# Second attention: softmax sums as products on TensorE, the reciprocal on ACT, and the input rows on Pool

## The edit

The probabilities stay unnormalised. TensorE multiplies the turned probabilities not only by the values but also by a constant 0/1 matrix (`head_keys`), which gives each head's sum, repeated over its 8 columns, in PSUM (`sums_ps`). ACT takes Ln of it and then Exp of the negative, and DVE multiplies the attention output by that, in place of ACT's copy to `o_t`. The turning of the probabilities moves from the values step to the softmax step, one step earlier, with two buffers of `probs_t`; TensorE's product with the values moves to right behind the scores. Pool makes the input rows two tiles ahead, in two instructions, instead of DVE in one. ACT's Ln and Exp for the two normalisations become one pair over both.

```diff
+        def norm_b_2(eng, tensor_scalar, i):     # as norm_b, with rs_a for rs_b, slot 4 + (i + OUT_2) % 4
...
         def dve_second_attention(dve):
...
-                if i_rows is not None:
-                    dve.wait_ge((s.y0, s.y1, s.y2, s.y3)[i_rows // TPB], 16)
-                    nc.vector.scalar_tensor_tensor(base[:, i_rows, :], base[:, i_rows, :], coef[:, 0, i_rows:i_rows + 1],
-                                                   res[:, i_rows, :], ALU.mult, ALU.add).then_inc(s.base, 1)
...
-                i, = tiles(t, SOFTMAX_2)
-                if i is not None:
-                    dve.wait_ge(s.exp, seen + i + 1)
-                    nc.vector.tensor_reduce(rec[:, i % 2, 0, :], expd[i % 2].rearrange("p (h k) -> p h k", k=NKEY),
-                                            AX.X, ALU.add).then_inc(s.sum, 1)
...
-                    nc.vector.reciprocal(rec[:, i % 2, 1, :], rec[:, i % 2, 0, :]).then_inc(s.rec, 1)
...
                 i, = tiles(t, SCORES_2)
                 if i is not None:
                     dve.wait_ge(s.scores, seen_twice + i + 1)
                     nc.vector.tensor_reduce(mx[:, :].rearrange("p (g h) -> p g h", g=GROUPS), scores_ps, AX.X,
                                             ALU.max).then_inc(s.max, 1)
+                i_values, = tiles(t, VALUES_2)
+                if i_values is not None:
+                    dve.wait_ge(s.rec, seen + i_values + 1)
+                    nc.vector.tensor_tensor(o_t[:, :], o_ps, sums_r[:, 1, :], ALU.mult).then_inc(s.o_t, 1)
+                if i is not None:
                     dve.wait_ge(s.max, seen + i + 1)
...
         def act_second_attention(act):
...
+                i, = tiles(t, VALUES_2)
+                if i is not None:
+                    act.wait_ge(s.o, i + 1)
+                    nc.scalar.activation(sums_r[:, 0, :], sums_ps, ACT.Ln).then_inc(s.sum, 1)
+                    act.wait_ge(s.sum, seen + i + 1)
+                    if i >= 1:
+                        act.wait_ge(s.o_t, i)
+                    nc.scalar.activation(sums_r[:, 1, :], sums_r[:, 0, :], ACT.Exp, scale=-1.0).then_inc(s.rec, 1)
+                i, i_query = tiles(t, SOFTMAX_2, QUERY_2)
...
-                if i is not None:
-                    act.wait_ge(s.o, i + 1)
-                    nc.scalar.copy(o_t[:, :], o_ps).then_inc(s.o_t, 1)
...
+            def add_first_experts(i):
+                if i % TPB == 0:
+                    pool.wait_ge((s.y0, s.y1, s.y2, s.y3)[i // TPB], 16)
+                nc.gpsimd.tensor_scalar(base[:, i, :], base[:, i, :], coef[:, 0, i:i + 1], None, ALU.mult
+                                        ).then_inc(s.base, 1)
+                pool.wait_ge(s.base, 2 * i + 1)
+                nc.gpsimd.tensor_tensor(base[:, i, :], base[:, i, :], res[:, i, :], ALU.add).then_inc(s.base, 1)
+
+            for i in range(AHEAD):
+                add_first_experts(i)
             for t in STEPS_2:
+                if t + AHEAD < NT:
+                    add_first_experts(t + AHEAD)
...
-                i, = tiles(t, SOFTMAX_2)
-                if i is not None and i < NT - 1:
-                    pool.wait_ge(s.rec, seen + i + 1)
-                    probabilities(nc.gpsimd.tensor_tensor, L, i)
...
         def pe_second_attention(pe):
...
                     last.then_inc(s.scores, 1)
+                i, = tiles(t, VALUES_2)
+                if i is not None:
+                    pe.wait_ge(s.probs_t, seen_twice + (i + 1) * NC)
+                    if i >= 1:
+                        pe.wait_ge(s.o_t, i)
+                    for c in range(NC):
+                        for g in range(GROUPS):
+                            nc.tensor.matmul(ps[rows_of[g], 7, 0:P], value_blk[:, i // TPB, c, rows_of[g]],
+                                             probs_t[:, (i % 2 * NC + c) * GROUPS + g, :], start=(c == 0),
+                                             stop=(c == NC - 1))
+                    for c in range(NC):
+                        for g in range(GROUPS):
+                            last = nc.tensor.matmul(ps[rows_of[g], 7, P:2 * P], kc("head_keys")[:, rows_of[c]],
+                                                    probs_t[:, (i % 2 * NC + c) * GROUPS + g, :], start=(c == 0),
+                                                    stop=(c == NC - 1))
+                    last.then_inc(s.o, 1)
...
+                    pe.wait_ge(s.exp, seen + i_turn + 1)
+                    if i_turn >= 1:
+                        pe.wait_ge(s.probs_t, seen_twice + i_turn * NC)
+                    turn_probs(i_turn, 0)
```

More of the change, by code:

```diff
@@ L60 @@
                   ("row_plus_1", 2), ("tile_number", 2 * NT), ("expert_rank", E), ("head_local", GH),
-                  ("slot_edges", NT), ("key_number", NKEY), ("pad_rows_plus_nt", MAXSLOTS)):
+                  ("slot_edges", NT), ("key_number", NKEY), ("pad_rows_plus_nt", MAXSLOTS), ("head_keys", len(GCHUNKS) * GH * HD1)):
     CONST_COLS[_name] = (_at, _n)
@@ L191, in gated_stack @@
         w_slot = score_mat[:, :, :].rearrange("p b c -> p (b c)")[:, 0:4 * FFN].rearrange("p (k f) -> p k f", k=2)
-        probs_t = sb("probs_t", [P, len(GCHUNKS) * GROUPS, P])
+        probs_t = sb("probs_t", [P, 2 * len(GCHUNKS) * GROUPS, P])
+        sums_r = sb("sums_r", [P, 2, P])
         mx = sb("mx", [P, H1])
@@ L670, in gated_stack @@
         seen, seen_twice = NT, 2 * NT
-        q_ps, o_ps, out_ps = ps[:, 6, 2 * P:3 * P], ps[:, 7, 0:P], ps[:, 7, P:2 * P]
+        q_ps, out_ps, o_ps, sums_ps = ps[:, 6, 2 * P:3 * P], ps[:, 6, 3 * P:4 * P], ps[:, 7, 0:P], ps[:, 7, P:2 * P]
         logit_2_ps = ps[:, 5, 0:E]
@@ L677, in by_head @@
             return row.rearrange("p (g h k) -> p g h k", g=GROUPS, k=NKEY)
+        def norm_b_2(eng, tensor_scalar, i):
+            s, slot = att, 4 + (i + OUT_2) % 4
+            eng.wait_ge(s.rs_a, seen + i + RSTD_B_2)
+            if i >= RING:
+                eng.wait_ge(s.xo_turned, seen + i - RING + 1)
+            eng.wait_ge(stored(s)[i % RING], (seen + i) // RING * 16)
+            tensor_scalar(xo[:, i % RING, :], res[:, i, :], mv[:, slot, 0:1], rs[:, slot, 1:2], ALU.subtract,
+                          ALU.mult).then_inc(s.xo, 1)
         def dve_second_attention(dve):
@@ L684, in dve_second_attention @@
                     dve.wait_ge(s.xo, seen + i)
-                    norm_b(dve, nc.vector.tensor_scalar, NT, i)
+                    norm_b_2(dve, nc.vector.tensor_scalar, i)
                 i, = tiles(t, LOGITS_2)
@@ L698, in dve_second_attention @@
                 if i_rows is not None:
-                    dve.wait_ge(s.base, i_rows + 1)
+                    dve.wait_ge(s.base, 2 * i_rows + 2)
                     nc.vector.bn_stats(stats[:, i_rows % 2, :], base[:, i_rows, :]).then_inc(s.st_a, 1)
@@ L712, in dve_second_attention @@
                         dve.wait_ge(s.xo, seen + i_out - 3)
-                    nc.vector.bn_aggr(mv[:, 4 + i_out % 4, :], stats[:, 2 + i_out % 2, :]).then_inc(s.mv_b, 1)
-                i, = tiles(t, SOFTMAX_2)
-                if i is not None:
-                    dve.wait_ge(s.exp, seen + i + 1)
-                    nc.vector.tensor_reduce(rec[:, i % 2, 0, :], expd[i % 2].rearrange("p (h k) -> p h k", k=NKEY),
-                                            AX.X, ALU.add).then_inc(s.sum, 1)
-                    dve.wait_ge(s.sum, seen + i + 1)
-                    if i >= 2:
-                        dve.wait_ge(s.probs, seen + i - 1)
-                    nc.vector.reciprocal(rec[:, i % 2, 1, :], rec[:, i % 2, 0, :]).then_inc(s.rec, 1)
[L723 to L726, removed]
+                    nc.vector.bn_aggr(mv[:, 4 + (i_out + OUT_2) % 4, :], stats[:, 2 + i_out % 2, :]).then_inc(s.mv_b, 1)
                 i, = tiles(t, SCORES_2)
@@ L746, in act_second_attention @@
                     act.wait_ge(s.sub, seen_twice + i + 1)
+                    if i >= 2:
+                        act.wait_ge(s.turned, seen_twice + (i - 1) * NC)
                     nc.scalar.activation(expd[i % 2], sub, ACT.Exp, scale=L.scale).then_inc(s.exp, 1)
@@ L757, in act_second_attention @@
                     nc.scalar.copy(xo_t[:, i_router % 2, :], xo_ps).then_inc(s.xo_t, 1)
-                i, i_query = tiles(t, VALUES_2, QUERY_2)
+                i, = tiles(t, VALUES_2)
[7 more added lines that the diff above has]
+                i, i_query = tiles(t, SOFTMAX_2, QUERY_2)
                 for c in range(NC):
                     if i is not None:
-                        size = GCHUNKS[c][1]
+                        size, at = GCHUNKS[c][1], (i % 2 * NC + c) * GROUPS
                         act.wait_ge(s.turned, seen_twice + i * NC + c + 1)
-                        nc.scalar.copy(probs_t[0:size, c * GROUPS:(c + 1) * GROUPS, :],
+                        nc.scalar.copy(probs_t[0:size, at:at + GROUPS, :],
                                        ps[0:size, turn_banks[c], :].rearrange("p (g n) -> p g n", g=GROUPS)
@@ L768, in act_second_attention @@
```

(60 more changed lines are left out.)

## The program it belongs to

```
x = x + tanh(g_ffn[0]) * L0_ffn(...)             # rows that enter the second attention
q = einsum('bsd,hde->bhse', layernorm(x), Wq)    # 16 heads of 8
k, v from ctx                                    # 77 keys in each of 4 batches
scores = einsum('bhqe,bhke->bhqk', q, k) / sqrt(8); keys past valid_lens get -1e6
attn = softmax(scores)
x = x + tanh(g_xattn[1]) * (einsum('bhqk,bhke->bhqe', attn, v) @ Wo)
```

## Where the time went without the edit

| what | value |
|---|---|
| time, median of 3 runs (lowest to highest) | 438.77 us (436.82 to 438.9) |
| the profiled execution | 436.03 us |
| its span | 434.2 us |
| PE / DVE / ACT / POOL busy, whole span | 75% / 65% / 46% / 55% |
| second attention, 193 to 282 us: PE / DVE / ACT / POOL busy | 72.82 / 81.49 / 60.98 / 52.40 us of 89 |
| TensorE's granted clock there | 0.89 |

### One profiled run, no edit

How to read it: one execution, slowest core, us unless ns; L and a number is a source line. 1 busy time by engine, 2 the same in 40 slices (tenths; PEclk the granted TensorE clock), 3 DMA queues, 4 the chain that set the end, 5 groups by cost and what they waited for, 6 DMA issues and landing times.

```text
span 434.2 us, 8475 instructions
## 1 busy us (share of the span) xinstructions
PE 327.6 (75%) x2650; PEld 269.6 (62%) x2651; DVE 284.4 (65%) x712; ACT 200.0 (46%) x540; POOL 240.7 (55%) x233
## 2 busy tenths in 40 slices
PE   1878999955999999167788888871499988888700
PEld 1546788733999999125465655540389877787600
DVE  2539999966355554278999988858756654455424
ACT  3565777645233323135667676663233323332222
POOL 1255787733477764235656656500377777777712
PEclk9998999975899999657989899995579999999955
DMA  6792000000111110392000000010011111111163
GB/s 213 304 358 59 12 20 21 25 26 12 36 44 50 48 48 26 111 325 68 2 14 14 14 13 14 10 29 1 6 50 50 56 48 54 48 49 53 50 190 115
DMA packets 19348, 29.18 MB, mean 67 GB/s; under 512 B 4349, under 2 KB 11313, under 8 KB 19185
## 3 DMA queue, kind: packets, MB, share of 16 engines
q1 hardware_dynamic: 14625, 19.55, 13.9%
q0 software_dynamic: 3968, 8.13, 6.1%
q10 hardware_dynamic: 720, 1.05, 0.7%
HBM read 21.51 MB, written 7.21 MB: 66 GB/s over the span
## 4 chain that ended last, share of the span: by engine, by line
PE 40%; DVE 19%; POOL 15%; issue 9%; ACT 9%; DMA 5%; SPq 0%; DVEq 0%; ACTq 0%; POOLq 0%
PE ps L1132 13%; POOL y_scratch L1082 7%; PE ps L1142 6%; POOL xg L1075 6%; DVE work L735 4%; DVE mx L730 4%; DVE rec L717 4%; PE ps L653 3%; ACT work L747 3%; PE ps L632 3%; PE ps L817 3%; PE ps L1055 2%; PE ps L601 2%; PE ps L332 1%; POOL work L567 1%
## 5 line engine op out<-in xcount | busy, mean ns | idle before, releaser
L1132 PE MATMUL ps<-xg_t,score_mat 128*128 128x128 f32 x680 | 92.0, 286 | 0.3 <-issue 0.2
L1132 PEld LDWEIGHTS ps<-xg_t,score_mat 128*128 128x128 f32 x680 | 84.7, 199 | 2.1 <-issue 1.1
L1082 POOL DMA_INDIRECT y_scratch<-y_out,ids_put x62 | 63.7, 1028 | 30.3 <-DVE y_out L1211 16.9
L567 POOL TENSOR_TENSOR work<-work,rec 128x616 f32<-128x616 f32 (+1 forms) x30 | 52.0, 1732 | 47.1 <-DVE rec L722 32.2
L1075 POOL DMA_INDIRECT xg<-xn_scratch,ids_get x62 | 61.1, 985 | 29.5 <-issue 16.8
L1142 PE MATMUL ps<-w_down,work 128*128 x496 | 65.2, 275 | 0.1
L1142 PEld LDWEIGHTS ps<-w_down,work 128*128 128x128 f32 x496 | 60.2, 192 | 0.3 <-issue 0.3
L1157 ACT COPY xg_t<-ps 128x128 f32<-128x128 f32 x62 | 16.4, 265 | 79.1 <-PE ps L1122 79.1
L1188 DVE COPY score_mat<-shared 128x512 f32 (+1 forms) x62 | 33.3, 539 | 19.0 <-PE ps L1132 12.4
L1203 DVE TENSOR_TENSOR work<-ps,b_up 128x512 f32<-128x512 f32 x39 | 26.9, 689 | 24.4 <-PE ps L1132 24.3
L1196 DVE TENSOR_TENSOR work<-ps,work 128x512 f32<-128x512 f32 x23 | 15.9, 692 | 27.6 <-PE ps L1132 15.8
(11 more groups left out here) (192 smaller groups left out, 635.2 us busy)
## 6 DMA issues: line engine op xcount, KB each, us to landing
shared<-in_w SPq DMA_DIRECT2D x1, 4096.0 KB, 18.5
xn_scratch<-xo SPq DMA_DIRECT2D x32, 64.0 KB, 1.7
shared<-in_w SPq DMA_DIRECT2D x1, 2048.0 KB, 10.7
base<-y_scratch SPq DMA_DIRECT2D x6, 256.0 KB, 4.1
res<-in_x SPq DMA_DIRECT2D x1, 1024.0 KB, 7.3
xg<-xn_scratch,ids_get POOLq DMA_INDIRECT x62, 2.6
y_scratch<-y_out,ids_put POOLq DMA_INDIRECT x62, 2.3
wkv_sb<-in_wkv SPq DMA_DIRECT2D x1, 512.0 KB, 3.4
```

What stands on the lines that cost most here:

```text
L567: tensor_tensor(e, e, spread(rec[:, i % 2, 1, 0:layer.heads], [P, layer.heads, NKEY], 2), ALU.mult).then_inc(att.probs, 1)
L1082: pool.indirect_dma_start(y_dram, bass.IndirectOffsetOnAxis(ap=ids_put[:, j:j + 1].bitcast(U32), axis=0), y_out[:, j % RING, :], None).the ...
L1132: last = nc.tensor.matmul(bank[:, c % 4 * P:(c % 4 + 1) * P], w_slot[:, q, c * P:(c + 1) * P], xg_t[:, q, :], start=True, stop=True)
```

## Timing with the edit

Run time went down by 1.2%.

The changed kernel takes 432.85 us (median, 431.76 to 434.96), the kernel before in the same comparison 438.58 us (436.82 to 438.9). The ratio is 0.9883, interval 0.9837 to 0.9929: about 5.7 us less. The profiled execution took 432.59 us.

The account below looks back on a forecast made before the run. A new ring of about 5.5 us a step, closing through DVE's subtraction, was to bound the second attention, not TensorE. 4.5 us from steps, 3.5 less 1.2 at the end, minus 1.5 at the start: about 5 us less, 433.5 us (427 to 439.5).

Parts of the forecast that it names:

- three of its terms: Second attention: 4.5 us gained over 15 steps, 1.5 us lost on first rows, last tile 3.5 us less and 1.2 more.
- a settled step of 5.5 us: Second attention, end of one subtraction to the next: scores through TensorE, ACT and DVE to subtraction, summed to 5.5 us.
- the 4.3 us that the forecast gave for DVE alone: Second attention: what DVE alone would need per step, about 4.3 us, were no new ring of waits formed.
- only one ending of the ring: Second attention: new ring closes through DVE's product (0.3 us) with ACT's reciprocal, then the subtraction (1.45 us).
- 4.5 us from the 15 steps: Second attention: ring shrinks by 0.3 us a step, not 1.7, giving about 4.5 us over 15 steps.
- the mean of 5.94 us a step: Kernel before, second attention: 15 steps from first to last softmax sum take 89.1 us, 5.94 us each.
- The danger that the forecast named: TensorE at lower clock for a third of the stage: those steps 1.7 us longer, kernel 442 us; slower outcome 0.11.
- 1.5 us for the first rows: Start of second attention: first rows, two Pool instructions instead of one on DVE, cost about 1.5 us.
- the end of the stage 2.3 us shorter: Last tile of second attention: about 3.5 us of old work lost, about 1.2 us of new work added.
- 3.5 us for the last tile's sum, reciprocal and multiplication: End of second attention: the last tile loses about 3.5 us of sum, reciprocal and multiplication.
- 1.2 us of new work: End of second attention: the last tile gets about 1.2 us of new work.
- about -5.3 (given as 5): Whole second attention: steps, last tile and first rows together, stated by the prediction as about 5 us less.

## Afterwards

### Why the time was forecast well though three of its terms were not

The time came out within the range and near its middle, but only the length of a settled step was forecast well; the other terms were wrong and cancelled. That the total fitted so well was in part luck.

**Main cause: a ring of waits gave way to a shorter one.** Before, each step of the second attention went round DVE's subtraction, ACT's exponential, DVE's sum and reciprocal, DVE's maximum and the next subtraction: 5.79 us. With sum and reciprocal gone from DVE, and the maximum running beside the exponential, that ring is no longer the longest. A new one is, 5.46 us round, through TensorE and ACT. The 15 steps from the first subtraction to the last took 79.72 us for 89.08, 9.36 us less, where the stage as a whole gained 4.47. It was shown from both sides: with DVE's sum put back alone, unused, the step was 5.62 to 5.86 us and the kernel took 437.98 us, as the kernel before does (ratio 0.9996, in part by chance, as the 3.9 us that the first rows lost on Pool are still in it); with the new products on TensorE made twice, the step grew by 0.66 us, their whole length, and the kernel took 443.63 us.

**Right: a settled step of 5.5 us, not the 4.3 us that the forecast gave for DVE alone.** DVE is busy 31.96 us in eight settled steps, 4.0 us in each. The step was summed from the end of one subtraction to the end of the next. Forecast and measured: scores 0.97 and 0.98 us; values and sums 1.3 and 1.45; transposes 0.4 and 0.38; ACT's copies 0.45 and 0.46; Ln and Exp 0.6 and 0.52; DVE's product 0.3 and 0.24; subtraction 1.45 and 1.43. Together 5.5 and 5.46 us. Part of the gain that DVE's load would allow is lost by the order on ACT: the reciprocal stands behind two copies that wait for TensorE's transposes, which stand behind the sums. With Ln and Exp moved ahead of the copies, and nothing else, the step was 5.02 us and the kernel took 426.58 us. The Trainium skill, page "PSUM — Partial Sum Buffer", section "Engine vs sequencer instructions", says that ACT's, DVE's and Pool's queues are strictly first in, first out. The trace agrees: the sums were finished 0.41 us before the first copy began, and Ln still ran behind both copies.

**Incomplete: only one ending of the ring was named.** The forecast closed it through DVE's subtraction. The chain of waits closes it through ACT's copy of the probabilities and TensorE's last turn and output product; in the changed kernel the two are equally long. Behind both stands TensorE's own work: it is busy 40.09 us in eight settled steps, 5.01 us in each, where the 5.79 us steps of the kernel before have 4.6 to 4.7 at full clock in the middle of the stage. With Ln and Exp ahead of the copies DVE's ending alone would, by an estimate from these lengths, have allowed 4.8 us, but the step was 5.02 us and TensorE was busy all of it, 40.20 of 40.20 us. So TensorE, which by the forecast wasn't the limit, came within 0.45 us a step of being it.

**Wrong: 4.5 us from the 15 steps; measured 9.36 us.** The difference of settled steps gives 15 x 0.33 = 4.95 us. Another 2.2 us come from four steps of the kernel before that took 6.26 to 6.43 us, and 2.2 us from steps of the changed kernel at either end of the stage, where fewer tiles are in work and ACT makes only one of its two copies: one of 4.60 us and five of 5.18 to 5.20. The old ring was no shorter there: the first two steps of the kernel before took 5.79 us as well. The forecast took one middle step for all, although it named the mean of 5.94 us a step too. Each of the four long steps stands right behind a step with a mean granted clock of 0.53 to 0.71. Busy times and granted clock ahead of one such fall and in it, in the kernel before, and of settled steps of the changed kernel (length, then PE, PEld, DVE, ACT, POOL, clock):

```profile
216.00:221.50 5.50, 4.02 (x53) 2.51 (x49) 5.20 (x10) 3.90 (x12) 3.51 (x3) 1.00 0.04 12
221.50:225.70 4.20, 4.20 (x28) 3.35 (x27) 3.90 (x10) 2.82 (x6) 2.21 (x3) 0.59 0.07 20
```

```profile
224.90:268.57 43.67, 40.09 (x640) 30.68 (x640) 31.96 (x67) 33.23 (x89) 13.93 (x19) 1.00 0.05 14
```

A granted clock of 0.59 means that most of the stretch ran at 1.2 GHz; before it fell, TensorE was busy 4.02 of 5.50 us. In the changed kernel's settled steps it is busy 92% and the clock stays at 2.4 GHz. The danger that the forecast named, a lower clock for the longer TensorE part, didn't come in these steps, where the clock went the other way; apart from the start, where both kernels had it, only the end of the stage ran at the lower clock.

**Wrong: 1.5 us for the first rows; measured 3.92 us.** One pair of Pool instructions was counted, but five pairs of about 1.1 us stand in Pool's program ahead of the first normalised tile. With the rows back on DVE alone, the first subtraction came 7.62 us behind the first row, as before, steps stayed at 5.46 us, and the kernel took 427.7 us: this half of the change is a loss. The Trainium skill, page "GPSIMD Engine Reference", section "3. Performance versus the Vector engine", measures an addition of two inputs (N=2048, fp32) as 1.96 times slower on Pool than on DVE. The trace agrees that Pool is the slower one, with ratios of its own: an addition of 128x128 took 0.45 us on Pool and 0.29 us on DVE, and the same normalisation of 128x128 took 0.80 us on Pool and 0.35 us on DVE.

**Wrong: the end of the stage 2.3 us shorter; measured 0.97 us longer.** The forecast took off 3.5 us for the last tile's sum, reciprocal and multiplication and added 1.2 us of new work. From the last subtraction to the last product with the values it did get shorter, but by 1.89 us: 5.99 for 7.88. But from there to the output product it takes 2.98 us for 1.55, with the sums, the wait behind ACT's copy, Ln, Exp and DVE's product in a row. And from the output product to the last logits, for which the forecast had no term, it takes 5.88 us for 4.45. Of these 1.43 us, 0.55 us stand ahead of the next transpose, which in the changed kernel waits for DVE's addition to the output (it began 0.87 us behind the output product, 283.60 - 282.73, and 0.32 us behind it before, 289.22 - 288.90). The other 0.88 us come behind it. Busy times and clock there, in the changed kernel and in the kernel before:

```profile
284.30:288.61 4.31, 3.21 (x11) 2.23 (x11) 1.01 (x5) 1.53 (x7) 0.00 (x0) 0.51 0.11 33
```

```profile
288.90:293.40 4.50, 2.62 (x14) 1.77 (x14) 2.15 (x11) 2.19 (x10) 0.00 (x0) 1.00 0.18 47
```

The last transposes and logits of the changed kernel run at 1.2 GHz, those of the kernel before at 2.4; a transpose takes 0.45 to 0.46 us in the one and 0.27 to 0.31 us in the other. This end was read from the traces only; no kernel was run for it, so its causes are not shown by experiment.

Terms together: -9.36 + 3.92 + 0.97 = -4.47 us in the stage, forecast about -5.3 (given as 5); the medians differ by 5.7 us. The difference between 4.47 and 5.7 us isn't explained by these traces.

### What to carry to other kernels

When work leaves the longest ring of waits, sum the next ring in each engine's program order before counting the gain; here 1.7 us left and 0.33 us was won. Add up the busy time of the engine that gets the work, too: TensorE's 5.0 us a step was the limit that came next. Look at what stands between a result and the one instruction that waits for it: placing two ACT instructions ahead of two copies was worth 0.44 us a step. Work moved to an idle engine to run ahead can stand in front of the first tile; count all that the program puts there, not one of them.

### What the runs showed of the hardware

Of TensorE's clock: in the kernel before it fell to 1.2 GHz in the midst of the stage, after a stretch in which TensorE was busy 4.02 of 5.50 us at a clock of 1.00. Four of the 15 steps, each right behind a step with a mean clock of 0.53 to 0.71, were 0.47 to 0.64 us longer than the others. In the changed kernel, busy 92%, and in the one with Ln and Exp first, busy 40.20 of 40.20 us, settled steps had a clock of 1.00 throughout; so had the one with DVE's sum put back, busy 58.88 of 68.63 us. More work on TensorE came with fewer lost steps.

The 24 passes of 32 columns each for the sums took 0.66 us on the path, and 48 took 1.31 us: 27 ns a pass, with nothing saved or lost by doubling.
